# A routed unit's row transposes issued one a slot behind the tile's own transpose, and a shared unit's rows stored in one transfer

**Trace summary.** The page is one execution under the profiler, slowest core; times in us unless marked ns, Lnnn a source line. Parts: engine busy times, 40 slices in busy tenths (PEclk is TensorE's granted clock), DMA queues, the critical chain, the costliest instruction groups (busy, mean ns, idle before and its releaser), DMA issues.

```text
span 935.6 us, 20950 instructions
## 1 busy us (share of the span) xinstructions
PE 752.2 (80%) x6172; PEld 611.1 (65%) x6172; DVE 576.1 (62%) x1782; ACT 432.8 (46%) x1063; POOL 532.0 (57%) x594
## 2 busy tenths in 40 slices
PE   1366676879899998989899898889997979998830
PEld 1144353658778795868778696868785868887720
DVE  3487796987768686868869376948783330102221
ACT  3546655345554544545555355345542434344310
POOL 4257455555564566675465737684655455356553
PEclk9989797889999998999999899999998989999975
DMA  6643534244461346354243615251335343445531
GB/s 185 178 132 117 125 134 147 68 127 138 135 193 42 114 136 192 97 142 119 86 115 91 161 40 138 61 158 47 102 98 149 89 125 104 106 101 136 149 109 42
DMA packets 175550, 110.57 MB, mean 118 GB/s; under 512 B 96707, under 2 KB 149067, under 8 KB 175446
## 3 DMA queue, kind: packets, MB, share of 16 engines
q1 hardware_dynamic: 167254, 92.44, 34.4%
q0 software_dynamic: 8192, 16.79, 6.6%
HBM read 24.22 MB, written 65.01 MB: 95 GB/s over the span
## 4 chain that ended last, share of the span: by engine, by line
PE 32%; SPq 23%; DVE 19%; issue 10%; DMA 7%; POOL 6%; ACT 3%; POOLq 0%; DVEq 0%; ACTq 0%
PE bank L1222 31%; SPq L426 12%; DMA xTt<-xhl 4%; SPq L440 3%; DVE prod L902 3%; POOL yg L614 3%; DVE y L912 3%; SPq L405 2%; SPq L433 2%; SPq L396 2%; POOL rows L597 2%; SPq L389 1%; DMA yg<-in_L_ffn_bfc 1%; DVE y L911 1%; DVE xres L956 1%
## 5 line engine op out<-in xcount | busy, mean ns | idle before, releaser
L1222 PE MATMUL bank<-wexp,hid 128*128 (+1 forms) x1920 | 266.1, 283 | 5.0 <-ACT yw L741 4.4
L1222 PEld LDWEIGHTS bank<-wexp,hid 128*128 128x128 f32 x1920 | 246.5, 195 | 16.3 <-issue 7.7
L735 ACT ACTIVATE hid<-bank 128x512 f32<-128x512 f32 x240 | 141.0, 594 | 191.2 <-PE bank L1222 178.6
L1222 PE MATMUL bank<-kv,toep 128*128 128x256 f32 x512 | 143.5, 407 | 29.9 <-DVE prod L902 15.7
L1222 PE MATMUL bank<-xX,wexp 128*128 128x128 f16 x2112 | 152.4, 220 | 3.6 <-ACT hid L735 1.6
L597 POOL DMA_INDIRECT rows<-xhl,slots x128 | 127.9, 999 | 43.9 <-issue 36.7
L614 POOL DMA_INDIRECT yg<-rows,slots x128 | 125.1, 978 | 46.0 <-issue 36.7
L573 POOL TENSOR_TENSOR kv<-rkv 128x512 f32<-128x512 f32 x128 | 135.3, 1072 | 12.2 <-PE bank L1222 12.0
L1222 PEld LDWEIGHTS bank<-xX,wexp 128*128 x2112 | 126.5, 98 | 16.2 <-issue 5.5
L1222 PEld LDWEIGHTS bank<-kv,toep 128*128 128x128 f32 x512 | 93.0, 200 | 47.4 <-issue 28.7
L1222 PE MATMUL bank<-xTt,wexp 128*128 128x512 f16 x192 | 60.0, 427 | 45.6 <-DMA xTt<-xhl 34.1
(11 more groups left out here) (184 smaller groups left out, 1074.9 us busy)
## 6 DMA issues: line engine op xcount, KB each, us to landing
rows<-zeros SPq DMA_DIRECT2D x140, 256.0 KB, 2.6
rows<-yw SPq DMA_DIRECT2D x176, 64.0 KB
shared<-yw SPq DMA_DIRECT2D x64, 64.0 KB
acc<-shared SPq DMA_DIRECT2D x16, 256.0 KB
out<-ob SPq DMA_DIRECT2D x16, 256.0 KB, 2.4
xres<-in_L_attn_x SPq DMA_DIRECT2D x7, 512.0 KB, 7.3
xX<-rows SPq DMA_TRANSPOSE x176
yg<-in_L_ffn_Wfc SPq DMA_DIRECT2D x8, 256.0 KB, 2.7
```

The source lines that it names most:

```text
L735: act.activation(hid[:, n % 2, j, :], bkF[j % 2][:, :], ACT.Gelu_apprx_tanh, scale=FC_DESCALE)\
L1222: return pe.matmul(o, lhsT, rhs, start=start, stop=stop, **k)
```

**Timings so far.**

| what | value |
|---|---|
| time, median of 3 runs | 944.12 us (938.81 to 944.46) |
| the profiled execution | 937.3 us, its span 935.6 us |
| TensorE matmul busy | 752.2 us (80%) |
| VectorE busy | 576.1 us (62%) |
| GpSimd busy | 532.0 us (57%) |
| ScalarE busy | 432.8 us (46%) |
| queue of the DMAs that SP issues | 34.4% of the 16 DMA engines' time |
| share of PE in the chain of waits | 32% |
| share of the SP queue in it | 23% |
| of that, the row transposes of `x_load` | 12% |
| time from the issue of `xTt`'s transpose to its landing | 3.1 to 5.0 us, median 3.3 us |

**Reference program.**

```python
x = x + _layernorm(attn(_layernorm(x)))          # RWKV: projections, decayed scores, group norm, gate
x = x + _layernorm(moe(_layernorm(x)))

def moe(x):                                      # xf: (8192, 128), HIDDEN = 512
    shared = new_gelu(xf @ Wfc_s + bfc_s) @ Wproj_s + bproj_s
    probs = softmax(xf @ Wr)
    topk_p, topk_i = top_k(probs, 2)             # normalized, put into gate
    for e in range(8):
        h = new_gelu(xf @ Wfc[e] + bfc[e]) @ Wproj[e] + bproj[e]
        routed = routed + h * gate[:, e:e + 1]
    return shared + routed
```

**Modification.** A routed unit's four row transposes are put in four slots in a row, one in each, rather than all in the first, and a unit's begin no sooner than four slots after the unit's before. In each slot the tile's own transpose `b_xT` now stands ahead of the row transposes and of the stores. The rows of a shared unit are stored by one DMA of 256 KB in place of four of 64 KB, and the count of the store semaphore follows.

```diff
 for k, n in enumerate(X_NO):
     g = UNITS[n][1]
     z = 16 * LAST[g] + Z_SCAT + 5
-    put(LOAD_AT, max(z, 4 * UNIT_M[X_NO[k - 2]] + 1) if k >= 2 else z, k)
+    loaded = max(z, 4 * UNIT_M[X_NO[k - 2]] + 1, loaded + BLK) if k >= 2 else z + BLK * k
+    for b in range(BLK):
+        put(LOAD_AT, loaded + b, (k, b))
...
         def past_store(eng, n):
             if n >= 0:
-                past(eng, f"y_st{n % 2}", 16 * BLK * (n // 2 + 1))
+                past(eng, f"y_st{n % 2}", 16 * sum(BLK if UNITS[m][0] == "X" else 1 for m in range(n % 2, n + 1, 2)))
...
-            def x_load(k):
+            blocks_at = {}
+
+            def x_load(k, b):
                 n = X_NO[k]
                 g, i = UNITS[n][1:]
-                if i == 0:
-                    sp.wait_ge(s["t_n"], NT * (g + 1))
-                    past_tiles(sp, "disp", LAST[g] + 1, 16 * 2 * Q)
-                if k >= XB:
-                    sp.wait_ge(s["b_fc"], J * (X_NO[k - XB] + 1))
+                if b == 0:
+                    if i == 0:
+                        sp.wait_ge(s["t_n"], NT * (g + 1))
+                        past_tiles(sp, "disp", LAST[g] + 1, 16 * 2 * Q)
+                    if k >= XB:
+                        sp.wait_ge(s["b_fc"], J * (X_NO[k - XB] + 1))
+                    blocks_at[k] = row_regs(g, i, 0)
                 dst = xX[k % XB][:, :].rearrange("p (k h t) -> p k h t", k=BLK, h=2)
-                for b, v in enumerate(row_regs(g, i, 0)):
-                    sp.dma_start_transpose(dst[:, b], rows_of[g][bass.ds(v, P), :].bitcast(F16))\
-                      .then_inc(s[f"u_in{k % XB}"], 16)
+                sp.dma_start_transpose(dst[:, b], rows_of[g][bass.ds(blocks_at[k][b], P), :].bitcast(F16))\
+                  .then_inc(s[f"u_in{k % XB}"], 16)
 
             def y_store(n):
                 if UNITS[n][0] == "S":
                     sp.wait_ge(s["y_ev"], n + 1)
-                    for b in range(BLK):
-                        sp.dma_start(shared_of[UNITS[n][1]][:, qs(b)], yw[n % 2][:, qs(b)])\
-                          .then_inc(s[f"y_st{n % 2}"], 16)
+                    sp.dma_start(shared_of[UNITS[n][1]], yw[n % 2][:, :]).then_inc(s[f"y_st{n % 2}"], 16)
                     return
...
                 t = tile_at(z, Z_XT)
                 if t is not None:
                     a_xT(t)
-                for k in LOAD_AT.get(z, ()):
-                    x_load(k)
+                u = tile_at(z, Z_XT2)
+                if u is not None:
+                    b_xT(u)
+                for k, b in LOAD_AT.get(z, ()):
+                    x_load(k, b)
                 for n in STORE_AT.get(z, ()):
                     y_store(n)
-                u = tile_at(z, Z_XT2)
-                if u is not None:
-                    b_xT(u)
```

More of the change, by code:

```diff
@@ L461, in _ @@
                     a_xT(t)
-                for k in LOAD_AT.get(z, ()):
-                    x_load(k)
-                for n in STORE_AT.get(z, ()):
-                    y_store(n)
                 u = tile_at(z, Z_XT2)
@@ L468, in _ @@
                     b_xT(u)
+                for k, b in LOAD_AT.get(z, ()):
+                    x_load(k, b)
+                for n in STORE_AT.get(z, ()):
+                    y_store(n)
                 for i in range(EXP):
```

**After the run.** Change in run time: -3.5%.

The changed kernel takes 905.05 us (median of 4 runs, 903.86 to 909.76) against 942.55 us before (4 runs, 938.81 to 944.46). The ratio is 0.9649 with a 95% interval of 0.9602 to 0.9696: it is faster by 3.5%, or 33 us of 942.55 us (29 to 38 us). The two medians alone differ by 37.5 us, which is the far end of that interval.

What follows compares the result with a forecast made beforehand. TensorE was taken as the fullest engine mid-kernel, waiting most for xTt (34.1 us); 944 us less 30 us of that wait plus 12 us taken back gave 926 us, 8 times in 10 between 910 and 943 us.

Steps and rivals of the forecast that it cites:

- the sum from the wait to the time: Mid-kernel: 944 us, less 30 us of TensorE's wait on xTt, plus 12 us taken back, gives 926 us.
- the give-back: Mid-kernel, VectorE (with prod, TensorE's next wait) and GpSimd follow closely and take back some 12 us of the gain.
- The strongest way to a slower kernel: Near the end two units, behind a store waiting for VectorE, come 6.5 us late each: 957 us if the gain fails.

**Why the prediction was right on the side and wrong on the size.**

**The main cause.** The time came from the place of the tile's own transpose `xTt` in the SP queue. Before, it stood behind four row stores in 13 of the 16 tiles, and in four of these behind the four row transposes of a routed unit too; in one of them it was issued 12.7 us after its data were ready. TensorE waited 34.1 us for it; after, 5.5 us. Moving it to the head of its slot, and nothing else, gave 0.970 (0.967 to 0.9731) of the time before, where the whole change gave 0.9649 (0.9602 to 0.9696), and brought the wait to 9.7 us. The prediction read this rightly: it said that the order of the queue and not VectorE's data held the transpose back, and that 30 us of the wait would go; 28.6 us went with the whole change.

**The step that failed** is the sum from the wait to the time, "944 - 30 + 12 = 926": 30 us less wait for the transpose, 12 us taken back by VectorE and GpSimd, and nothing for the matmuls themselves, whose time it so took as fixed. Two things were off in it. Between the two profiled executions the terms were 28.6 us less wait, 8.6 us taken back and 10.6 us less matmul time.

The first is a term that was left out, the price of a long wait in TensorE's clock. Behind each of the five waits of 3.0 to 6.1 us in the middle of the kernel the first three matmuls took 1.44 us instead of 0.81 us, and the granted clock was 0.72 over 12 us around one of them, which is a mixture of the two levels, 1.2 and 2.4 GHz. After the change, with these waits gone, the same 6172 matmuls took 741.6 us instead of 752.2 us, 10.6 us less, and 10.0 us of that fell in the five tiles. That the lower clock costs time of its own was shown by filling the five waits with 76 matmuls whose result nobody reads, while the queue stayed as it was: the kernel did more work and got faster, ratio 0.9906 (0.9876 to 0.9935), 6 to 12 us. The 10.6 us are one pair of profiles, though, and not a steady figure: with the transpose moved and nothing else changed, four of the five waits went (for the fifth, 3.8 us, the transpose took 6.25 us to land) and the kernel took 3.0% less, but the matmuls took 751.0 us. Those ahead of the first shared unit took 5.1 us more than before, although that unit came only 0.7 us later. That the term is there could have been read before: the 1.44 and the 0.81 us stand in the rows of the kernel before. The Trainium skill, page "TensorE: Matmul & The Clock Gate", section "HAM oscillation — how this bites in real kernels", describes this: TensorE waits for a DMA between tiles, its clock gate falls to half the rate, and the next tile starts cold. The traces here agree, with 1.44 us behind the long waits against 0.81 us behind those of 0.2 to 2.4 us in the same kernel.

The second is the give-back, which was put too high and in part at the wrong place. The prediction let VectorE's `prod` and GpSimd take back 12 us. The wait on `prod` stayed (15.7 to 15.3 us); all other waits of TensorE together grew by 8.6 us, 9.4 us of it a new wait on `xX` and 3.5 us more on GpSimd's `kend`, less what others lost. The account of the two profiles is then 28.6 us less wait on `xTt`, 8.6 us taken back, 10.6 us less matmul time and 0.8 us of idle time that has no row: 31.4 us, the difference of the spans.

**The single store was sized from an untypical row, and has a part that the prediction did not have.** The prediction let one store in place of four save three quarters of 3.25 us of the queue per tile, 2.4 us. The four took 3.25 us in one tile, but 2.04 us in the median, and the single one takes 0.58 us, so it saves 1.5 us. Still it counts: alone it gave 0.9836 (0.9788 to 0.9885), and with the other two parts in place going back to four stores gave 0.9729 (0.9705 to 0.9754), 0.8% above the whole change. In that last step TensorE's wait on `xTt` was the same 5.5 us, so the store saves time by some other way than this wait; which one is not shown. Put on the transpose's new place alone it gave 0.9665 (0.9638 to 0.9692) rather than 0.970 (0.967 to 0.9731), which the intervals do not tell apart.

**The spreading of a unit's row transposes over four slots is no part of the gain once `xTt` goes first.** The prediction gave it no term of its own, and here that was right. Alone it gave 0.9845 (0.9805 to 0.9885), but with the transpose's place and the single store kept, undoing it left 0.9665 (0.9638 to 0.9692), the same within the intervals; with four stores, the place alone gave 0.970 and the place with the spreading 0.9729 (0.9705 to 0.9754). The place, the spreading and the store, each alone, give 3.0, 1.55 and 1.6%, 6.2% together, and 3.5% in fact: they shorten one and the same wait, so their gains don't add. Alone they bring it from 34.1 us to 9.7, 17.5 and 25.9 us, which would be 49 us less if it added up.

**The strongest way to a slower kernel was real but small.** The prediction feared that a unit's last blocks would come late near the end, behind stores that wait, for 957 us in all. It does happen; the timelines of TensorE and of the SP queue after the change show it:

```profile
814.74 1.39 PE L1225 MATMUL bank<-xX,wexp 128*128 128x128 f16 x12 [4.83 <-DMA xX<-rows]
```

```profile
807.10 1.13 SPq L454 DMA_DIRECT2D out<-ob  x2
808.37 1.18 SPq L431 DMA_TRANSPOSE xX<-rows  x1
809.66 0.52 SPq L449 DMA_DIRECT2D acc<-shared  x1
810.31 3.06 SPq L431 DMA_TRANSPOSE xX<-rows  x2
```

The blocks come with the output stores and the reload between them, and TensorE stood 4.83 us. But the five waits of this kind sum to 9.4 us, not 13 us for two units, and the gain did not fail. With the four transposes bunched again, `xTt` first and the single store kept, no such wait appears, and the time is the same within the intervals (0.9665 against 0.9649), so the waits on `xX` cost nothing that was measured.

**What to carry to other kernels.**

Where one queue issues everything, ask for each transfer that an engine waits for what stands ahead of it in its slot, and put the transfer with the nearest reader first. A check for it is the time from the end of the producer to the issue of the transfer, 12.7 us in tile 10 here. Price a wait of the fullest engine with its echo: look at how long the same matmuls take behind the long waits and behind the short ones, until they are equal again, and add the difference. And when a change has three parts that all shorten one wait, don't add their gains: here the transpose's place alone gave 3.0 of the 3.5%.

**What the runs showed of the hardware that was not expected.**

The two kinds of transposing DMA hold the SP queue for almost the same time, though one moves four times the data: one row transpose of 128x128 float32 (64 KB, from DRAM) for a median of 1.18 us, and `xTt`'s (256 KB, from on-chip memory) for 1.25 us. They differ in their source as well as in size, so that size does not matter is not shown by itself. The kind of DMA does matter: a plain store to `shared` holds it for a median of 0.44 us at 64 KB and 0.58 us at 256 KB. Four row transposes in a row held the queue for a median of 5.2 us before the change. The Trainium skill says, on the page "DMA: Bandwidth & Descriptors", section "Rules for kernel authors", that spreading DMAs over the issuing engines does not help bandwidth and saves only the sequencer's issue time. No run here spreads them; what the runs show is that issue time can count, as its order in one queue alone was worth 3.0%.

Extra matmuls that change nothing can pay: 76 of them, placed in the five long waits, made the kernel 0.9% faster (0.65 to 1.24%).
